# Two heads of a pair on separate halves of the PE array's rows, in the score matmuls of an attention kernel with ALiBi

### What is the reference?

```python
q, k, v = split(xn @ W_qkv + b_qkv)                 # 16 heads, D = 8, T = 1024
bias = slopes[:, None, None] * minimum(s - t, 0)    # s: key, t: query
scores = einsum('bhtd,bhsd->bhts', q, k) / sqrt(D) + bias
w = softmax(scores, axis=-1)
y = einsum('bhts,bhsd->bhtd', w, v)
```

### Which lines change?

Head a gets rows 64a to 64a + 62 of both staged tensors, and both of its score matmuls contract over these rows alone. `k_stage` loses its plane per head and the memory fill that zeroed it. Halves are issued as (half, head) in place of (head, half), in phase 1 too; `scores` alternates the heads region by region. The order within a step changes from half, weigh, half, scores, half, scores, half to half, half, weigh, scores, half, half, scores. Each unit is staged by nine loads in place of seven, and the maxima by two in place of one.

```diff
-MAIN = 2 * (QK + MX)
-ALL = MAIN + 2 * BR
+MAIN = QK + MX
+ALL = MAIN + BR
+HB = P // 2
...
-FIRST_HALVES = [(v, a, j, h) for v, a in ((0, 0), (0, 1), (1, 0)) for j in range(NT) for h in range(2)]
+FIRST_HALVES = [(v, a, j, h) for v, js in ((0, range(NT)), (1, range(NT // 2))) for j in js for h in range(2)
+                for a in range(2)]
...
-        k_stage = sb("k_stage", [P, RING, 2, 2, T], BF16)
+        k_stage = sb("k_stage", [P, RING, 2, T], BF16)
...
-                    nc.gpsimd.memset(k_stage[:, :, :, :, :], 0.0).then_inc(k_blank, 1)
...
     def products(a):
-        return slice(a * QK, (a + 1) * QK)
+        return slice(a * HB, a * HB + QK)
...
             ins = nc.tensor.matmul(
                 psum[:, bank, s0 - h * 512:s1 - h * 512],
-                q_stage[0:rows, slot, j * P:(j + 1) * P],
-                k_stage[0:rows, slot, a, form, s0:s1], start=True, stop=True)
+                q_stage[a * HB:a * HB + rows, slot, j * P:(j + 1) * P],
+                k_stage[a * HB:a * HB + rows, slot, form, s0:s1], start=True, stop=True)
...
-        sp.dma_start(q_stage[2 * QK:MAIN, slot, :], m_rows[:, :]).then_inc(m_staged[slot], 16)
+        for a in range(2):
+            sp.dma_start(q_stage[most(a), slot, :], m_rows[a * MX * NT:(a + 1) * MX * NT, :]).then_inc(m_staged[slot], 16)
...
-            j, h = 2 * (i % CT) + k // 2, k % 2
+            a, h = k % 2, k // 2
             if i < CT:
-                return None if beyond(t, v + 1) else (t, v + 1, 1, j, h)
-            return None if beyond(t, v + 2) else (t, v + 2, 0, j, h)
+                return None if beyond(t, v + 1) else (t, v + 1, a, i + CT, h)
+            return None if beyond(t, v + 2) else (t, v + 2, a, i - CT, h)
...
                     for t0, t1, form, rows in regions_by_queries(i, c):
-                        ins = nc.tensor.matmul(
-                            psum[:, 2 * c + a, t0 - c * 512:t1 - c * 512],
-                            k_stage[0:rows, slot, a, form, i * P:(i + 1) * P],
-                            q_stage[0:rows, slot, t0:t1], start=True, stop=True)
-                    if a == 1:
-                        ins.then_inc(s_ready, 1)
+                        for a in range(2):
+                            ins = nc.tensor.matmul(
+                                psum[:, 2 * c + a, t0 - c * 512:t1 - c * 512],
+                                k_stage[a * HB:a * HB + rows, slot, form, i * P:(i + 1) * P],
+                                q_stage[a * HB:a * HB + rows, slot, t0:t1], start=True, stop=True)
+                    ins.then_inc(s_ready, 1)
...
                         max_part(0)
+                        max_part(1)
                         if i >= LAG:
                             weigh(t, v, i - LAG)
                         elif not start:
                             weigh(t, v - 1, NT + i - LAG)
-                        max_part(1)
-                        scores(t, v, i, 0, 0)
-                        scores(t, v, i, 0, 1)
+                        scores(t, v, i, 0)
                         max_part(2)
-                        scores(t, v, i, 1, 0)
-                        scores(t, v, i, 1, 1)
                         max_part(3)
+                        scores(t, v, i, 1)
```

More of the change, by code:

```diff
@@ L58 @@
 MAX_LINKS = 5
-LOADS = 7
+LOADS = 9
 HALVES = 2 * NT * 2
@@ L130, in build @@
         psum = ctx.enter_context(nc.psum_tensor("psum", [P, 8, 512], F32))
-        k_blank = sem("k_stage_blank")
         v_zero = sem("v_stage_blank")
@@ L135, in build @@
             nc, sem, sb, psum, k_stage, q_stage, v_stage, factor, negmax, m_min, m_pad, nought, values, ident_b,
-            k_blank, q_parts, k_parts, q_rows, k_rows, const_rows, factors)
+            q_parts, k_parts, q_rows, k_rows, const_rows, factors)
         with ExitStack() as ph:
@@ L264, in _ @@
                     sp.dma_start(iota[:, :, :], iota_in).then_inc(s_w, 16)
-                @block.gpsimd
-                def _(pool):
-                    nc.gpsimd.memset(k_stage[:, :, :, :, :], 0.0).then_inc(k_blank, 1)
                 @block.vector
@@ L310, in unit_steps @@
 def unit_steps(nc, sem, sb, psum, k_stage, q_stage, v_stage, factor, negmax, m_min, m_pad, nought, values, ident_b,
-               k_blank, q_parts, k_parts, q_rows, k_rows, const_rows, factors):
+               q_parts, k_parts, q_rows, k_rows, const_rows, factors):
     fixed = sem("fixed_rows_staged")
@@ L331, in products @@
     def products(a):
-        return slice(a * QK, (a + 1) * QK)
+        return slice(a * HB, a * HB + QK)
     def most(a):
-        return slice(2 * QK + a * MX, 2 * QK + (a + 1) * MX)
+        return slice(a * HB + QK, a * HB + MAIN)
     def bias(a):
-        return slice(MAIN + a * BR, MAIN + (a + 1) * BR)
+        return slice(a * HB + MAIN, a * HB + ALL)
     def stage_fixed(sp):
-        sp.wait_ge(k_blank, 1)
         for slot in range(RING):
@@ L346, in stage_fixed @@
                 for form in range(2):
-                    sp.dma_start(k_stage[most(a), slot, a, form], bits[0, 0:MX]).then_inc(fixed, 16)
+                    sp.dma_start(k_stage[most(a), slot, form], bits[0, 0:MX]).then_inc(fixed, 16)
     def stage(sp, t, v):
@@ L354, in stage @@
                      factors[bass.ds(u % PAIRS, 1)].rearrange("o p a t -> (o p) a t")).then_inc(staged[slot], 16)
-        sp.dma_start(q_stage[0:2 * QK, slot],
-                     q_parts[bass.ds(u, 1)].rearrange("o a c d t -> (o a c d) t")).then_inc(staged[slot], 16)
-        sp.dma_start(q_stage[2 * QK:MAIN, slot], bits[1]).then_inc(staged[slot], 16)
         for a in range(2):
+            sp.dma_start(q_stage[products(a), slot],
+                         q_parts[bass.ds(u, 1), a].rearrange("o c d t -> (o c d) t")).then_inc(staged[slot], 16)
+            sp.dma_start(q_stage[most(a), slot], bits[1, 0:MX]).then_inc(staged[slot], 16)
             sp.dma_start(
-                k_stage[products(a), slot, a],
+                k_stage[products(a), slot],
                 k_parts[bass.ds(u, 1), a].rearrange("o c d t -> (o c d) t").unsqueeze(1).to_broadcast(
@@ L363, in stage @@
             sp.dma_start(
-                k_stage[bias(a), slot, a],
+                k_stage[bias(a), slot],
                 k_bias[bass.ds(u % PAIRS, 1), a].rearrange("o r f t -> (o r) f t")).then_inc(staged[slot], 16)
@@ L369, in max_half @@
         u, slot = number(t, v), slot_of(v)
-        if j == 0 and a == 0 and h == 0:
+        if j == 0 and h == 0 and a == 0:
             pe.wait_ge(staged[slot], fill(t, v) * (LOADS * 16))
@@ L376, in max_half @@
                 psum[:, bank, s0 - h * 512:s1 - h * 512],
-                q_stage[0:rows, slot, j * P:(j + 1) * P],
-                k_stage[0:rows, slot, a, form, s0:s1], start=True, stop=True)
+                q_stage[a * HB:a * HB + rows, slot, j * P:(j + 1) * P],
+                k_stage[a * HB:a * HB + rows, slot, form, s0:s1], start=True, stop=True)
         ins.then_inc(half_ready, 1)
     def first_half(pe, v, a, j, h, bank):
-        wait(pe, half_used, v * HALVES + (a * NT + j) * 2 + h - 1)
-        max_half(pe, 0, v, a, j, h, bank + h)
+        wait(pe, half_used, v * HALVES + (j * 2 + h) * 2 + a - 1)
+        max_half(pe, 0, v, a, j, h, bank + a)
     def reduce_half(dve, t, v, a, j, h, bank):
         u, slot = number(t, v), slot_of(v)
-        dve.wait_ge(half_ready, u * HALVES + (a * NT + j) * 2 + h + 1)
+        dve.wait_ge(half_ready, u * HALVES + (j * 2 + h) * 2 + a + 1)
         nc.vector.tensor_reduce(negmax[:, slot, a, j, h:h + 1], psum[:, bank, :], AX_X, ALU.max,
@@ L439, in copy_maxima @@
         if not (isinstance(t, int) and v == 0):
-            act.wait_ge(m_staged[slot_of(v - 1)], fill(t, v - 1) * 16)
+            act.wait_ge(m_staged[slot_of(v - 1)], fill(t, v - 1) * 32)
         nc.scalar.activation(m_rows[:, :], psum[:, bank].bitcast(BF16)[0:2 * 3 * NT, 0:P], ACT.Copy).then_inc(mt_copied, 1)
@@ L862, in body @@
                         half = next(halves)
-                        steps.reduce_half(dve, 0, *half, half[-1])
+                        steps.reduce_half(dve, 0, *half, half[1])
                 if not beyond(c + 1):
@@ L1030, in _, with scores @@
             def _(pe):
-                def scores(t, v, i, c, a):
+                def scores(t, v, i, c):
                     u, slot = number(t, v), slot_of(v)
                     n = 2 * i + c
[L1035 to L1038, removed]
+                    if n == 0:
+                        pe.wait_ge(m_staged[slot], fill(t, v) * 32)
+                    wait(pe, e_ready, u * TILE_STEPS + n - 1)
                     for t0, t1, form, rows in regions_by_queries(i, c):
-                        ins = nc.tensor.matmul(
-                            psum[:, 2 * c + a, t0 - c * 512:t1 - c * 512],
-                            k_stage[0:rows, slot, a, form, i * P:(i + 1) * P],
-                            q_stage[0:rows, slot, t0:t1], start=True, stop=True)
-                    if a == 1:
```

(5 more changed lines are left out.)

### Where does the old version spend its time?

How to read it: one execution, slowest core, us unless ns; L and a number is a source line. 1 busy time by engine, 2 the same in 40 slices (tenths; PEclk the granted TensorE clock), 3 DMA queues, 4 the chain that set the end, 5 groups by cost and what they waited for, 6 DMA issues and landing times.

```text
span 984.5 us, 21668 instructions
## 1 busy us (share of the span) xinstructions
PE 936.3 (95%) x6528; PEld 439.1 (45%) x6528; DVE 839.5 (85%) x1493; ACT 607.7 (62%) x798; POOL 334.7 (34%) x583
## 2 busy tenths in 40 slices
PE   2789999889999999999999999999999999999997
PEld 1355565444444444444444444444444444444444
DVE  6998888789899899898998898898898998998932
ACT  3534434216677677676676676676676677776773
POOL 5235534233333333333333333333333333333331
PEclk9889999999999999999999999999999999999999
DMA  5154222100111111111111111111111111111002
GB/s 151 54 139 114 84 65 79 50 16 20 35 39 47 46 43 36 34 34 34 34 34 34 34 34 34 34 34 34 34 35 34 34 34 34 39 45 46 9 23 65
DMA packets 43049, 45.83 MB, mean 47 GB/s; under 512 B 7004, under 2 KB 32348, under 8 KB 43016
## 3 DMA queue, kind: packets, MB, share of 16 engines
q1 hardware_dynamic: 43016, 45.42, 16.3%
HBM read 30.33 MB, written 14.68 MB: 46 GB/s over the span
## 4 chain that ended last, share of the span: by engine, by line
PE 73%; DVE 3%; issue 1%; ACT 0%; DMA 0%; POOLq 0%; POOL 0%; ACTq 0%; DVEq 0%
PE psum L1058 25%; PE psum L375 24%; PE psum L1040 21%; DVE negmax L390 3%; PE psum L1089 1%; PE psum L1116 1%; PE psum L1103 0%; ACT probs L1191 0%; DMA q_stage<-m_rows 0%; POOLq L996 0%; POOL probs L1020 0%; DVE acc L1223 0%; ACT y_cols L1174 0%; ACT turned L1204 0%; ACT y_turned L1180 0%
## 5 line engine op out<-in xcount | busy, mean ns | idle before, releaser
L390 DVE TENSOR_REDUCE negmax<-psum 128x1 f32<-128x512 f32 x1024 | 669.3, 688 | 79.3 <-PE psum L375 74.9
L1191 ACT ACTIVATE probs<-psum 128x1024 f32<-128x1024 f32 x512 | 496.3, 1021 | 227.9 <-PE psum L1040 226.2
L375 PE MATMUL psum<-k_stage,q_stage 126*128 126x128 bf16 (+7 forms) x1792 | 364.2, 290 | 11.4 <-DVE negmax L390 5.8
L1020 POOL TENSOR_TENSOR probs<-probs,factor 128x256 f32<-128x256 f32 x256 | 187.0, 731 | 509.1 <-ACT probs L1191 509.1
L1040 PE MATMUL psum<-q_stage,k_stage 126*128 126x128 bf16 (+7 forms) x1792 | 306.8, 288 | 0.4 <-DMA q_stage<-m_rows 0.4
L375 PEld LDWEIGHTS psum<-k_stage,q_stage 126*128 126x128 bf16 (+1 forms) x1792 | 151.9, 97 | 305.5 <-DVE negmax L390 230.1
L1058 PE MATMUL psum<-probs,v_stage 128*32 128x512 f32 x2048 | 272.7, 604 | 1.8 <-POOL probs L1020 1.8
L1040 PEld LDWEIGHTS psum<-q_stage,k_stage 126*128 126x128 bf16 (+1 forms) x1792 | 150.9, 98 | 69.5 <-ACT probs L1191 8.8
L560 POOL TENSOR_TENSOR hid<-relu 128x512 f32<-128x512 f32 x32 | 42.5, 1344 | 95.1 <-ACT relu L720 95.1
L716 ACT ACTIVATE relu<-psum,bcol 128x512 f32<-128x512 f32 x32 | 21.9, 686 | 80.0 <-PE psum L639 80.0
L1058 PEld LDWEIGHTS psum<-probs,v_stage 128*32 128x32 f32 x2048 | 40.4, 108 | 66.6 <-issue 57.0
(11 more groups left out here) (95 smaller groups left out, 494.4 us busy)
## 6 DMA issues: line engine op xcount, KB each, us to landing
k_stage<-k_parts SPq DMA_DIRECT2D x64, 192.0 KB
q_parts<-parts SPq DMA_DIRECT2D x48, 128.0 KB, 2.3
k_parts<-parts SPq DMA_DIRECT2D x48, 128.0 KB, 2.3
q_stage<-q_parts SPq DMA_DIRECT2D x32, 192.0 KB
factor<-in_factors SPq DMA_DIRECT2D x32, 128.0 KB
k_stage<-in_k_rows SPq DMA_DIRECT2D x64, 48.0 KB
acc<-in_x SPq DMA_DIRECT2D x4, 512.0 KB, 5.8
out<-acc SPq DMA_DIRECT2D x8, 256.0 KB, 2.3
```

What stands on the lines that cost most here:

```text
L375: ins = nc.tensor.matmul(psum[:, bank, s0 - h * 512:s1 - h * 512], q_stage[0:rows, slot, j * P:(j + 1) * P], k_stage[0:rows, slot, a, form ...
L390: nc.vector.tensor_reduce(negmax[:, slot, a, j, h:h + 1], psum[:, bank, :], AX_X, ALU.max, negate=True).then_inc(half_used, 1)
L1020: nc.gpsimd.tensor_tensor(tile, tile, factor[:, slot], ALU.mult).then_inc(d_ready, 1)
L1191: nc.scalar.activation(probs[:, n % PROBS], psum[:, 2 * c:2 * c + 2, :], ACT.Exp).then_inc(e_ready, 1)
```

### How long did it take before?

| | before |
|---|---|
| median of 3 runs (lowest to highest) | 986.38 us (983.65 to 987.03) |
| span of the profiled execution | 984.5 us |
| TensorE (PE) busy | 936.3 us, 95% |
| weight loads (PEld) | 439.1 us, 45% |
| VectorE (DVE) busy | 839.5 us, 85% |
| ScalarE (ACT) busy | 607.7 us, 62% |
| GpSimd (POOL) busy | 334.7 us, 34% |
| chain that ended last | PE 73%, DVE 3%; by line 1058 25%, 375 24%, 1040 21% |

### What was predicted before the run?

TensorE bounds phase 2 at 2.8 us a step; after the change VectorE would, at 2.6 us. Three quarters of its 73 us idle time recovered: 986 less 54 is 932 us, 8 times in 10 between 914 and 962.

### Did it help?

Faster: a run takes 1.5% less time than it did.

The changed kernel takes 969.63 us, the median of 4 runs (966.9 to 973.16), against 986.28 us for the kernel before in the same comparison. The ratio is 0.9846, 95% interval 0.9818 to 0.9875: 1.5% faster, where 932 us was forecast. The profiled execution has a span of 967.8 us, 16.7 us less than that of before.

The account below looks back on a forecast made before the run.

Parts of the forecast that it names:

- Matmuls of the two heads on separate row halves run together: Phase 2 step: adjacent matmuls of both heads overlap; perfect pairing takes four times 0.22 us off, leaving TensorE near 1.9 us.
- The weight loads don't become the bound: Phase 2 step: 14 weight loads at 97 ns plus the weighing make 2.4 us even if none overlapped.
- VectorE becomes the bound: Phase 2 step: four reductions of about 0.65 us make 2.6 us; gain at most VectorE's idle time, about 73 us.
- a quarter is lost: Phase 2: first two halves wait for banks freed 0.65 us apart, don't pair, delay the third; 54 of 73 us gained.
- The sum itself: Whole kernel: 986 us less all of VectorE's idle time in phase 2, 73 us, or 913 us without the wait.
- Phase 1, the extra small loads and the missing memory fill are nearly neutral: Outside the phase 2 step work: these three parts of the change should hardly alter the time.
- The other side: Phase 2 rival: row halves don't overlap, shape changes drain the array, step keeps 2.8 us, about 1,010 us; slower given 0.07.
- the second term in it: Phase 2, within that rival: two halves waiting ahead of the weighing add 0.1 us to each of 250 steps.

### Why was the prediction right in direction and wrong in size?

The main cause: the change has two parts that pull against each other. Giving each head its own row half, with the loads that this needs, is worth 48 us (that part alone took 938.35 us against 986.11). The new order of a step gives 31 us back (alone, on the kernel before, it took 1,017.21 us). Of the order, one move is enough to explain the loss: with the weighing (probabilities times values) put back between the first and the second half of a step, and all else as changed, the kernel took 933.38 us in place of 969.63. The new order makes TensorE and VectorE wait for each other around a loop of 2.72 us a step; with the weighing put back that loop is 2.49 us.

Point by point:

- *Matmuls of the two heads on separate row halves run together.* Right. A pair of 512 columns ended 0.38 us after its start, where two took 0.60 us, and TensorE was busy 832 us in place of 936.
- *The weight loads don't become the bound.* Right: weight loads fell from 439 to 326 us of busy time, and what sets the step is the wait told of next.
- *VectorE becomes the bound, so most of its idle time, 73 us, is recovered; a quarter is lost because the first two halves of a step wait for banks freed one after the other and hold up the weighing.* This is the step that failed. The mechanism was named, and its price was set far too low: 19 us were forecast, and with the weighing put back ahead of the second half the kernel was 36 us faster. VectorE's idle time did not fall but went from 20.1 to 24.2 us in 200 us. TensorE takes its program in order, and the four halves of a step go through three PSUM banks in turn: the second half waits until the reduction of the third half of the step before is done, and the weighing, the first score pair and the next third half stand behind it. That third half's reduction is what the next second half waits for. So a step is a loop: 0.75 us from the start of the reduction to the second half, 0.32 to the weighing, 0.99 to the scores, 0.24 to the third half, 0.42 to its reduction, 2.72 us in all, where a step was 2.85 us before. The forecast summed TensorE's work (1.9 to 2.4 us) and VectorE's (2.6 us) and took the larger; neither sets a step that waits crosswise.
- *The sum itself, 986 less 73 us, or 913 us, for a kernel without that wait.* No run shows a kernel without it. With the weighing put back, VectorE ran 19 reductions without a gap, at 2.49 us a step, but one in four still started only when its half was done: a shorter loop of the same kind, from the second half's reduction to the next first half, the weighing and the next second half. Four reductions 0.60 us apart, as they stand where nothing holds them up, would be 2.4 us by estimate, so VectorE was near to being the bound and no more. (The Trainium skill, "TensorEngine Tiling (Array Packing)", section "PSUM Bottleneck", says that tiling speeds TensorE but not the emptying of PSUM; the trace agrees, since a reduction takes 682 ns there and 688 ns in the kernel before.) That run's 933.38 us lie next to the 932 forecast by luck, since the 932 held 19 us for the wait. Against 913, VectorE still idled 13.4 us in 200, about 45 us over the 676 us of its phase 2, and its reductions took about 27 us less than the sum had (2.49 us in place of 2.60 in 248 steps); both are estimates from these numbers.
- *Phase 1, the extra small loads and the missing memory fill are nearly neutral.* Right for phase 1: the first maxima are staged at 216.3 us, before at 216.2. For the loads it holds in the changed kernel and not beyond it. A unit of the changed kernel has five ordinary steps of 2.71 us and one of 2.83 us on average (median 2.73) in which TensorE may wait for the unit's loads, now nine; before, all six took 2.86. The two steps that also turn outputs and maxima took 3.33 and 3.30 us, before 3.29 and 3.15. That makes 23.03 us a unit in place of 23.57, and 31 units of it are the 17 us gained. With the weighing put back the ordinary steps are shorter and the wait for the loads comes out: its step took 3.1 us on average in place of 2.49, by estimate 19 us over 31 units. Seven loads at that pace, and the memory fill alone, were not tried.
- *The other side: row halves that don't overlap, 0.1 us more a step, 1,010 us.* The halves overlap, so it did not come about. But the second term in it, 0.1 us a step for two halves that wait ahead of the weighing, is what the new order alone costs in an ordinary step on the kernel before: 2.95 us in place of 2.85, and 1,017 us in all.

### What carries over to other kernels?

When an engine that takes its program in order gets faster, don't stop at comparing busy sums: follow one buffer around its ring, from the wait through everything queued behind it to the event that releases the same wait in the next round. If that path is about as long as the step, the faster engine buys little, and what helps is to take long independent work out of the path: with the weighing ahead of the second half's wait, the score pair no longer stood in it, and the step fell from 2.72 to 2.49 us. Two engines that each show idle time released by the other were the sign of it in this profile. And take an engine's own pace from a stretch in which nothing holds it up: the reductions started 0.65 us apart where TensorE set their pace, and 0.60 us apart where nothing held them up.

### What did the runs show of the hardware that was not expected?

Four reductions in a row took 2.60 us in the kernel before, and 2.48 to 2.50 us in the changed kernel and with either of its parts alone. In the kernel before it was TensorE that spaced them:

```profile
503.02 0.39 PE L375 MATMUL psum<-k_stage,q_stage 102*128 102x512 bf16 x1
503.68 0.39 PE L375 MATMUL psum<-k_stage,q_stage 126*128 126x128 bf16 x3
...
504.11 1.34 DVE L390 TENSOR_REDUCE negmax<-psum 128x1 f32<-128x512 f32 x2
```

These halves end at 503.41 and 504.07 us, and their reductions start 0.04 us behind, at 503.45 and 504.11. A reduction of 0.69 us still runs when the next one starts, 0.60 us after it where nothing holds it up, so such a wait is not in the idle time of VectorE (0.25 us a step). The 2.60 us of VectorE that the forecast took for its work held part of that wait.

In the changed kernel the granted clock was 0.51 from 219 to 233 us, at the start of phase 2, near the lower of TensorE's two levels (1.2 of 2.4 GHz), where it was 0.88 before; TensorE had been busy 5.88 of the 9 us ahead of it, and 5.74 before. It was 1.00 from 233 to 245 us in both, so this is a loss of about 5 us at most (an estimate: 14 us with 0.37 less clock) and no part of the main cause.
